# Probabilities times values in a fused decoder layer: one single-precision product per head in place of three products of split half-precision parts

## The diff under test

The values v and v2 are kept as one float32 array each, the two exponentials become one with a float32 result, the low part on GpSimd is gone, and one float32 product takes the place of three float16 ones. The distance of the stages (three units from scores to product) and the order of the rest stay. The value projections' low parts on VectorE (in jobs P4 and X2) are gone too.

```diff
-        v = sb("v", [P, 2, 2, NT, HEADS, 2 * HD + 1], F16, a)
+        v = sb("v", [P, 2, 2, NT, HEADS, HD + 1], F32, a)
...
-        v2_hi = sb("v2_hi", [CTX, 2, HEADS, HD + 1], F16, a)
-        v2_lo = sb("v2_lo", [CTX, 2, HEADS, HD], F16, a)
+        v2 = sb("v2", [CTX, 2, HEADS, HD + 1], F32, a)
...
-                self.p32 = sb(f"{name}_p32", [P, 2, HU * P], F32, a)
-                self.p_hi = sb(f"{name}_p_hi", [P, 4, HU * P], F16, a)
-                self.p_lo = sb(f"{name}_p_lo", [P, 4, HU * P], F16, a)
+                self.p = sb(f"{name}_p", [P, 4, HU * P], F32, a)
...
@@ transposes
-                        pe.wait_ge(att_.s_hi, unit(b, kk - 1))
-                        pe.wait_ge(att_.s_p32, unit(b, kk - 1))
+                        pe.wait_ge(att_.s_p, unit(b, kk - 1))
...
@@ weighted_values
-                    pe.wait_ge(att_.s_hi, unit(b, kk))
-                    pe.wait_ge(att_.s_lo, unit(b, kk))
+                    pe.wait_ge(att_.s_p, unit(b, kk))
...
-                            if att_ is A:
-                                vw = v[:, par, 1 - j, t, hd, :]
-                                vh, vl = vw[:, 0:HD + 1], vw[:, HD + 1:]
-                            else:
-                                vh, vl = v2_hi[:, par, hd, :], v2_lo[:, par, hd, :]
-                            hi = att_.p_hi[0:att_.keys, kk % 4, cols]
-                            lo = att_.p_lo[0:att_.keys, kk % 4, cols]
-                            dst = att_.o_bank[rows, hd * (HD + 1):(hd + 1) * (HD + 1)]
-                            pe.matmul(dst, hi, vh, start=True, stop=False)
-                            pe.matmul(dst[:, 0:HD], hi, vl, start=False, stop=False)
-                            last = pe.matmul(dst, lo, vh, start=False, stop=True)
+                            vw = v[:, par, 1 - j, t, hd, :] if att_ is A else v2[:, par, hd, :]
+                            last = pe.matmul(att_.o_bank[rows, hd * (HD + 1):(hd + 1) * (HD + 1)],
+                                             att_.p[0:att_.keys, kk % 4, cols], vw, start=True, stop=True)
...
@@ exps (ScalarE)
-                    if kk >= 2 or it.has(off - 1):
-                        act.wait_ge(att_.s_lo, unit(b, kk - 2))
-                    act.activation(att_.p_hi[0:n, kk % 4, :], att_.t_bank[0:n, :], ACT.Exp).then_inc(att_.s_hi, 1)
-                    act.activation(att_.p32[0:n, kk % 2, :], att_.t_bank[0:n, :], ACT.Exp).then_inc(att_.s_p32, 1)
+                    act.activation(att_.p[0:n, kk % 4, :], att_.t_bank[0:n, :], ACT.Exp).then_inc(att_.s_p, 1)
...
@@ jobs of VectorE
-                    elif name == "P4":
-                        last = low(v[:, par, 0, :, :, HD + 1:].rearrange("p t h d -> p (t h) d"),
...
-                        low(v2_lo[:, par, :, :],
...
@@ GpSimd
-                def low_part(att_, it, k):
...
-                    pool.tensor_tensor(att_.p_lo[0:n, kk % 4, :], att_.p32[0:n, kk % 2, :], att_.p_hi[0:n, kk % 4, :],
-                                       ALU.subtract).then_inc(att_.s_lo, 1)
```

More of the change, by code:

```diff
@@ L382, in __init__ @@
                 self.s_t = sem(f"{name}_transposed")
-                self.s_p32 = sem(f"{name}_p32_ready")
-                self.s_hi = sem(f"{name}_p_hi_ready")
-                self.s_lo = sem(f"{name}_p_lo_ready")
+                self.s_p = sem(f"{name}_p_ready")
                 self.s_pv = sem(f"{name}_pv_done")
@@ L395, in decoder_kernel @@
         s_job = {j: sem(f"job_{j}_products_done") for j in ORDER}
-        s_hi = {j: sem(f"job_{j}_high_part_ready") for j in ORDER if j not in ("B2", "D2")}
+        s_hi = {j: sem(f"job_{j}_high_part_ready") for j in ORDER if j not in ("B2", "D2", "P4")}
         s_got = {j: sem(f"job_{j}_evacuated") for j in ORDER}
@@ L781, in job @@
                                        scale=QK / (VS * WS)).then_inc(s_hi["X2"], 1)
-                        last = act.activation(v2_hi[:, par, :, 0:HD],
+                        last = act.activation(v2[:, par, :, 0:HD],
                                               bank[0:CTX, NC * CTX:NC * CTX + D].rearrange("p (h d) -> p h d", h=HEADS),
@@ L788, in job @@
                         last = act.activation(h_t[:, :, :], cols(bank, SEQ), ACT.Copy)
-                    last.then_inc(s_hi[name], 1)
+                    last.then_inc(s_got[name] if name == "P4" else s_hi[name], 1)
                 def duplicate_cross(it):
@@ L939, in job @@
                     off = STAGE[name[0]]
-                    if not it.has(off):
+                    if not it.has(off) or name == "P4":
                         return
@@ L954, in job @@
                         last = low(k_t[:, :, 1, :], cols(bank, SEQ), k_t[:, :, 0, :], QK / (XN * WS))
-                    elif name == "P4":
-                        last = low(v[:, par, 0, :, :, HD + 1:].rearrange("p t h d -> p (t h) d"),
-                                   bank[:, :].rearrange("p (g d) -> p g d", d=HD),
-                                   v[:, par, 0, :, :, 0:HD].rearrange("p t h d -> p (t h) d"), VS / (XN * WS))
                     elif name in ("B1", "D1"):
@@ L979, in job @@
                     elif name == "X2":
-                        low(v2_lo[:, par, :, :],
-                            bank[0:CTX, NC * CTX:NC * CTX + D].rearrange("p (h d) -> p h d", h=HEADS),
-                            v2_hi[:, par, :, 0:HD], VS / (VS * WS))
                         last = low(k2_t[:, :, 1, :], cols(bank, CTX), k2_t[:, :, 0, :], QK / (VS * WS))
@@ L1024, in _ @@
                     dve.memset(v[:, n, 0, :, :, HD:HD + 1].rearrange("p t h d -> p (t h) d"), 1.0)
-                dve.memset(v2_hi[:, :, :, HD:HD + 1].rearrange("p a h d -> p (a h) d"), 1.0).then_inc(s_init, 1)
+                dve.memset(v2[:, :, :, HD:HD + 1].rearrange("p a h d -> p (a h) d"), 1.0).then_inc(s_init, 1)
                 pipeline(dve, body)
@@ L1042, in subtract_cross @@
                                        ALU.subtract).then_inc(C.s_u, 1)
-                def low_part(att_, it, k):
[L1045 to L1052, removed]
-                    pool.tensor_tensor(att_.p_lo[0:n, kk % 4, :], att_.p32[0:n, kk % 2, :], att_.p_hi[0:n, kk % 4, :],
-                                       ALU.subtract).then_inc(att_.s_lo, 1)
                 def body(it):
                     for k in range(UNITS):
-                        low_part(A, it, k)
-                        low_part(C, it, k)
                         if it.has(CROSS):
```

## What the kernel has to compute

```python
def _L0_attn_ref(x, Wq, bq, Wk, bk, Wv, bv, Wo, bo):       # N_HEADS = 16, WINDOW = 64, hd = 16
    q = (x @ Wq + bq).reshape(B, S, H, hd).transpose(0, 2, 1, 3)
    ...
    scores = jnp.einsum('bhqd,bhkd->bhqk', q, k) * scale
    allowed = (j <= i) & (i - j < WINDOW)
    scores = jnp.where(allowed, scores, NEG_INF)
    attn = jax.nn.softmax(scores, axis=-1)
    out = jnp.einsum('bhqk,bhkd->bhqd', attn, v)
    return out.transpose(0, 2, 1, 3).reshape(B, S, D) @ Wo + bo
...
x = x + _L0_attn_ref(_layernorm(x), ...)
x = x + _L0_xattn_ref(ctx, ctx, _layernorm(x), mask, ...)   # 120 keys, same form, 16 heads of depth 16
x = x + _L0_ffn_ref(_layernorm(x), w_gate, w_up, w_down)
```

## Where the time went without the edit

| | |
|---|---|
| time, median of 3 runs | 2545.98 us (2542.95 to 2558.38) |
| span of the profiled execution | 2556.7 us |
| TensorE matmul (PE) busy | 2013.2 us (79%) |
| TensorE weight load (PEld) busy | 1209.7 us (47%) |
| VectorE (DVE) busy | 2001.0 us (78%) |
| ScalarE (ACT) busy | 1368.0 us (54%) |
| GpSimd (POOL) busy | 1057.0 us (41%) |

### One profiled run, no edit

One profiled execution on the slowest core, in us unless ns is written; L12 is line 12 of the kernel. 1 busy time (PEld: TensorE's weight loads), 2 busy tenths in 40 slices (PEclk: granted clock), 3 DMA queues, 4 the chain that ended last, 5 costly groups with the idle time before them and its releaser, 6 DMA issues. The chain is left out here.

```text
span 2556.7 us, 56255 instructions
## 1 busy us (share of the span) xinstructions
PE 2013.2 (79%) x19460; PEld 1209.7 (47%) x19460; DVE 2001.0 (78%) x3625; ACT 1368.0 (54%) x2132; POOL 1057.0 (41%) x923
## 2 busy tenths in 40 slices
PE   0699999999999999999999999996799910000099
PEld 0355556555555555555555555654344400000088
DVE  6467878787787777787778777876688869999787
ACT  0356656565565655665656656653344446666432
POOL 0135555555554555555555555564000024444300
PEclk9799999899998999998999999987899965555599
DMA  2111221211111211211112211111466656666687
GB/s 72 41 40 48 55 54 42 56 53 53 46 55 42 60 49 42 56 53 52 46 44 55 63 46 43 53 38 36 173 238 231 232 180 228 237 229 234 225 303 252
DMA packets 198842, 265.61 MB, mean 104 GB/s; under 512 B 31155, under 2 KB 97987, under 8 KB 198595
## 3 DMA queue, kind: packets, MB, share of 16 engines
q1 hardware_dynamic: 177344, 228.72, 28.2%
q10 hardware_dynamic: 21248, 33.56, 3.6%
HBM read 125.97 MB, written 109.05 MB: 92 GB/s over the span
## 5 line engine op out<-in xcount | busy, mean ns | idle before, releaser
L1039 POOL TENSOR_TENSOR cross_u<-cross_y,cross_mshift 128x480 f32<-128x480 f32 x256 | 252.5, 986 | 453.3 <-DVE cross_mshift L888 449.8
L1053 POOL TENSOR_TENSOR self_p_lo<-self_p,self_p_hi 128x512 f16<-128x512 f32 x256 | 295.5, 1154 | 330.3 <-ACT self_p L727 330.3
L1636 PE MATMUL bank<-w_down_t,o_hi 128*128 128x256 f16 x384 | 105.8, 276 | 367.1 <-DVE o_lo L1596 367.1
L549 PE MATMUL bank<-k_blk,q_dup 128*64 128x512 f16 (+1 forms) x768 | 312.3, 407 | 4.8 <-issue 3.7
L550 PE MATMUL bank<-k_blk,q_lo 64*64 64x512 f16 (+1 forms) x768 | 309.3, 403 | 0.0
L1053 POOL TENSOR_TENSOR cross_p_lo<-cross_p,cross_p_hi 120x512 f16<-120x512 f32 x256 | 297.9, 1164 | 11.9 <-ACT cross_p L727 11.8
L862 DVE TENSOR_REDUCE self_mx<-bank 128x4 f32<-128x512 f32 x256 | 175.6, 686 | 154.5 <-PE bank L550 154.4
L726 ACT ACTIVATE self_p_hi<-bank 128x512 f16<-128x512 f32 x256 | 154.0, 602 | 174.8 <-PE bank L594 168.2
L1441 POOL TENSOR_TENSOR o_prod<-o_g_n,o_sig 128x1536 f32<-128x1536 f32 x32 | 154.0, 4814 | 184.0 <-DVE o_sig L1463 184.0
L867 DVE SCALAR_TENSOR_TENSOR cross_y<-bank,mask_c 128x480 f32<-128x480 f32 x256 | 166.6, 651 | 66.0 <-PE bank L550 66.0
L1636 PEld LDWEIGHTS bank<-w_down_t,o_hi 128*128 128x128 f16 x384 | 38.0, 99 | 372.2 <-DVE o_lo L1596 367.6
(11 more groups left out here) (205 smaller groups left out, 6175.4 us busy)
## 6 DMA issues: line engine op xcount, KB each, us to landing
raw_scratch<-stage SPq DMA_DIRECT2D x64, 768.0 KB, 3.6
o_g_in<-raw_scratch SPq DMA_DIRECT2D x32, 768.0 KB, 4.6
u_in<-raw_scratch SPq DMA_DIRECT2D x32, 768.0 KB, 6.2
o_scratch<-o_sb ACTq DMA_DIRECT2D x32, 768.0 KB, 3.6
o_in<-o_scratch SPq DMA_DIRECT2D x16, 1536.0 KB, 9.6
x_scratch<-x SPq DMA_DIRECT2D x64, 256.0 KB, 2.2
x_in<-in_x_dram SPq DMA_DIRECT2D x32, 256.0 KB, 3.2
k_both<-k_t SPq DMA_DIRECT2D x128, 64.0 KB, 2.1
```

Source lines behind the costliest of these rows:

```text
L549: pe.matmul(dst, dup, keys[:, g, :, :], start=first, stop=False)
L1039: pool.tensor_tensor(C.u[:, r, :].rearrange("p (h n) -> p h n", h=HU), C.y[:, r, :].rearrange("p (h n) -> p h n", h=HU), C.mshift[:, r, :] ...
L1053: pool.tensor_tensor(att_.p_lo[0:n, kk % 4, :], att_.p32[0:n, kk % 2, :], att_.p_hi[0:n, kk % 4, :], ALU.subtract).then_inc(att_.s_lo, 1)
```

## Expected

The prediction took TensorE to bound the attention part: about 118 us more for float32 products, less 40 us for hiding in waits and VectorE's lost work, gave +78 us, 2624 us, with a range of 2535 to 2750 us.

## Measured

Slower: a run takes 7.8% more time than it did.

The changed kernel takes 2749.17 us (median of 4 runs, 2736.86 to 2762.46) against 2552.18 us (4 runs, 2542.95 to 2560.65) for the kernel before: ratio 1.0779, 95% interval 1.0719 to 1.0839. It is about 197 us slower, far more than the 78 us forecast and just inside the upper end of the range.

A forecast was written before the change was run, and what follows sets the result against it.

The forecast's parts named there:

- 78 us forecast: Whole kernel: 118 us more for the products less 40 us of relief, giving 2624 us.
- TensorE bounds the attention part: Attention part: TensorE busy 406 of 420 us, so work taken from ScalarE and GpSimd is off the path.
- One new product costs what a float32 transpose costs: Attention products: 12 a unit at 104 ns, 1.25 us, 0.46 us more than before, about 118 us over 256 units.
- this second part cancel against the fewer moving columns: Attention products: possible extra work per column over a transpose was let cancel against moving 17 columns, not 128; no net size.
- the case of two transposes a product: Attention products: if each new one costs two transposes, the kernel lands well above 2750 us; no separate chance given.
- A relief of 40 us: Attention part: waits partly hide the extra work and VectorE loses the values' low parts, 40 us off.
- The wait of the first score product: TensorE in attention: 56.5 us of waits on VectorE and the rest, to hide part of the extra work.
- The way to the other side: Attention products: 12 at 22 ns, 0.26 us for 0.79, saves up to 135 us, about 2450 us; faster by over 1%: 0.14.
- The estimate of +68 us: Attention products: four passes at 22 ns each, 88 ns a float32 product, +68 us before hiding.

## Looking back

### Why the prediction was wrong: the direction held, the price of a full-width product didn't

The main cause of the 197 us is the float32 product with a stationary operand of 128 columns in cross-attention. At full clock the 4 products of a unit went from 0.317 us (12 float16 ones) to 0.914 us, which makes 153 us over 256 units; made for cross-attention alone, the change cost 171 us (2716.53 us). With the 8 self products (0.490 to 0.576 us) it makes 175 us of work on the engine that sets the end of the attention part.

- **TensorE bounds the attention part, and relief for ScalarE and GpSimd is worth nothing.** Right. GpSimd lost 581 us of busy time, ScalarE 244 us, and TensorE stayed full, 408 us busy of 420 in the middle of the attention part (406 before).
- **One new product costs what a float32 transpose costs, 104 ns, be it self or cross: 1.25 us a unit, +118 us.** This is the step that failed. Measured are 72 ns for a self product and 228 ns for a cross product (0.914 us by 4, the late load behind the block included), together 1.49 us and +175 us. The trace has one record for a transpose and two for a product. For the full width each record costs about what a transpose does (100 to 114 ns against 104), so that a cross product costs two transposes; the prediction had let this second part cancel against the fewer moving columns, without a row for it, and these turned out to count for next to nothing (0.033 us a unit for four times as many). It named the case of two transposes a product, with a time well above 2750 us, but for all 12 products: it came true for the 4 cross products and not for the 8 self ones, which overlap. By the prediction's price cross was 127 us too low (4 times 124 ns a unit) and self 66 us too high (8 times 32 ns), so that by luck the two errors cancel in part, and the average of a product, 124 ns, looks not far off.
- **What sets the price.** Two runs show it to be the stationary operand, and one that it isn't the moving one. With four times the moving columns (68 for 17) the cross block grew by 0.033 us only, where 0.176 us would have come if each of its 8 records had to wait for its additional columns (22 ns). With the self products ordered so that neighbours use the same half of the array's columns, a record of 64 stationary columns took 52 ns, where one of 128 takes 100 to 114 ns (8 records in 0.80 us by the starts of the loads, 0.914 us by those of the matmuls). With neighbours in different halves the self records took 36 ns each. And with each cross product cut into two halves of 64 columns, 8 products took 0.557 us where 4 had taken 0.914 us, and the kernel 2605.1 us in place of 2749.17 us. A float16 product at full width took 26 ns. Halving the float16 cross products of the kernel before gained nothing: two halves followed at 31 ns, and the kernel took 17 us more. So halving pays in float32, where it brings 228 ns down to 139 (0.557 us by 4), and not in float16.
- By the Trainium skill, "TensorE: Matmul & The Clock Gate", section "Weight-path perf modes — Fast Weight Load (FWL) and DoubleRow", the fast load of weights is on for 128 columns and an input that is not float32. The trace agrees for the full width: 26 ns for a float16 product against 114 ns for each of the two records of a float32 one. The float16 halves fit it too, 31 ns for two against 26 ns for one, but no run here separates a lost fast load from the pace at which products follow one another.
- **A relief of 40 us from waits and from VectorE's lost work.** Mis-sized. TensorE's idle time in the attention part fell from 1806.0 - 1633.9 = 172 us to 1994.0 - 1840.2 = 154 us, 18 us. The wait of the first score product, which was to hide much of it, went from 56.5 to 54.8 us: after the change over half of it ends with VectorE, most of the other part with nothing that the profile shows, and the extra work of TensorE took next to nothing from it.
- **Nothing was said of the clock.** The granted clock fell: the lower level (1.2 GHz, against 2.4) was granted for 289 us of the attention part against 220 us, some 35 us of time if half of the additional 69 us is lost. So the profiled execution adds up: 175 - 18 + 35 = 192 us, with 187 us measured in the span. Of the 119 us between forecast and result the price of the products has 57 us (175 for 118), the relief 22 us (18 for 40) and the clock some 35 us. That the clock makes time of its own is borne out by the kernel with four times the moving columns, which has more work than the changed kernel (0.033 us a unit) and was 40 us faster, at a mean clock of 0.8965 against 0.8785, and by the runs of one and the same program (the change for cross-attention alone), 2687.9 us at 0.893 and 2723.2 us at 0.878. Why one kernel is granted less than another is not settled here; no run set the clock by itself.
- **The way to the other side**, a float32 product of 17 columns at hardly more than a float16 one, didn't come about for either shape. By the Trainium skill, "FP8 and Floating Point Precision", section "TensorE Precision Notes", a float32 product takes four passes of the array. The trace shows two records for each product, and no run shows how many passes a record holds. The estimate of +68 us, four passes at the 22 ns of a float16 product, was too low: a full-width product took 228 ns, over eight times the 26 ns of a float16 one, while a self product took 72 ns, under the estimated 88.

### What to carry to other kernels

A product with few moving columns (17 and 68 here) costs what its stationary operand costs to bring in, so price it by the stationary columns, by its type and by what its neighbour uses, not by its multiplications: in this kernel 26 ns for 128 float16 columns, 228 ns for 128 float32 columns, 72 ns for 64 float32 columns beside others in the other half. Count the records of such a product in a trace: a float32 transpose has one, a float32 product two. If such products must be in float32, cut them in halves of the array's columns and issue the halves in turn: that alone took the changed kernel from 2749.17 to 2605.1 us, although the three float16 products, at 2545.69 us in the same series, stayed ahead. Before engines off the path are relieved, look whether the bounding engine pays for it, and compare the granted clocks when a difference of 1 or 2% is to be explained.

### What the runs showed of the hardware

- Order alone is worth much: the same 8 float32 products took 0.576 us with the halves in turn and 0.829 us with one half after the other.
- The step from halves to an operand of the full width has a price of its own, some 0.09 us: when the cross products behind it were halved, the self block went from 0.576 to 0.488 us in float32 and from 0.490 to 0.403 us in float16, all of it behind the last record of the block.
- The lower clock doesn't slow every small product alike. In units wholly at the lower level the 12 full-width float16 cross products took 0.342 us (median of 26 units) for 0.317 us at full clock, while the 24 float16 self products took 0.758 us for 0.490, and the 4 full-width float32 ones 1.728 us for 0.914.
- After the full-width float32 products the first float16 load took 0.18 us, the ones behind it 0.10 us, in the loads after the cross block. After float32 products in halves it took 0.10 us (621.22 us in that kernel's trace), and a bfloat16 load behind float32 transposes takes 0.10 us too:

```profile
602.85 0.97 PEld L609 LDWEIGHTS bank<-v,cross_p 120*128 120x128 f32 x8
603.65 0.18 PEld L522 LDWEIGHTS bank<-w,cross_o_t 128*128 128x128 f16 x1
603.77 0.10 PEld L523 LDWEIGHTS bank<-w,cross_o_t 128*128 128x128 f16 x1
```

- The mean granted clock of a whole run depended on the kernel, in a way that repeated from run to run: 0.845 to 0.855 over the runs with the self products turned, 0.891 to 0.906 with the wide cross product.
